# A two-layer vision tower on one core: the first stage by halves of the images, and weight splits moved between other work

## The chip, the cores and the metric

One core of a Trainium2 chip runs the whole program. The metric is the time on the device in microseconds (us); the median of the runs is compared. The engines are TensorE (PE; PEld is its weight load), VectorE (DVE), ScalarE (ACT), GpSimd (POOL) and SyncE (SP), which here only issues DMAs. ScalarE and GpSimd issue DMAs too.

## The reference, cut to what matters

16 images of 96 x 96 are cut into 36 patches of 768 numbers each, 576 tokens in all. Both layers work on D = 192.

```python
xn = rms_norm(patches, g_in);  h = rms_norm(xn @ W_proj.T + b_proj, g_out)
# layer 0, state space; every image is a sequence of 36
x, z = split(layernorm(h) @ W_in.T)                  # 2 x 384
x  = silu(conv(x, 4 taps, causal, per channel) + b_conv)
dt = softplus(x @ W_dt.T + b_dt);  B, C = x @ W_B.T, x @ W_C.T   # 16 states
state = state * exp(dt * A) + (dt * x) * B;  y = sum(state * C)  # along the 36
h += ((y + x * D_skip) * silu(z)) @ W_out.T
# layer 0, experts: softmax router, best of 8, hidden 512, gate/up/down
# layer 1, attention: 12 heads over the 36 tokens of an image
# layer 1, experts: sqrt(softplus) router, best 2 of 8, plus a shared one, hidden 768,
#   silu(min(gate, 10)) * clip(up, -10, 10) @ W2, weights normalised to 1
```

## The kernel before, in words

The code writes one program per engine, and semaphores order them; each engine runs its own instructions in the order written. T = 576 tokens are NT = 6 tiles of TP = 96; a half (TH = 288) is eight images or three tiles. Channels are DC = 3 groups of 128.

**Start.** SP loads the token weights `wp`, the transposed patches `xT` in two halves, `win` and the rest; ScalarE's queue loads the patches again by tokens (`xtok`), of which it sums the squares (L827). TensorE multiplies six token tiles, VectorE scales (`embed`, L1153) and applies the output norm (`rms`, L1163), whose root ScalarE makes (L832, L820, L821). `norm` takes mean and variance of each tile and normalises (L1181), TensorE transposes, ScalarE copies (L844). Twelve in-projections of 288 columns (x, then z) rotate over four PSUM banks; VectorE copies x into a padded image (L1205) and convolves a whole channel group at once in SBUF (L1195, L1197, L1199), ScalarE applies SiLU. `bc` and `time_steps` then make B, C and dt on TensorE; VectorE splits B and C into bf16 parts (L1216 to L1220), and `low_steps`, ScalarE's `ln_exp` and `steps_of` make dt.

**State-space loop.** 24 units (half, channel group, four states) of two scans each. For each scan v TensorE spreads B rows into PSUM (`spread_b`), VectorE multiplies them by dt * x (`drive`, L1247) and scans (L1259); ScalarE makes the decays (L882); GpSimd multiplies the unit's four states by C (L1109) once both scans are done; TensorE sums them three units later (`sum_states`), and VectorE gates every four units (`skip_and_gate`). Product buffers are a ring of WORK = 5.

**Experts.** Tokens are sorted into tiles of 128 slots through DRAM: GpSimd scatters the rows (`sort`), tiles are loaded back, transposed (`turn_x`) and go through gate/up, SiLU (L948), product, split into two bf16 parts (L1362 in layer 0, L1353 and L1358 in layer 1, then L1365 and L1367), `turn_h` and down, in chunks of 256 hidden columns: two a tile in layer 0 (12 tiles), three in layer 1 (5 shared and 16 routed tiles). Each row carries a tag (its place in the output and its weight). `read_tags` (L1336) copies the next tile's tags, `use_tags` (L1343, L1344) moves a tile's tags to where the scatter reads them, and first waits until the scatter of two tiles ago has landed; `made` weights the finished tile (L1326; in layer 0 it first rounds, L1328, then weights, L1330), and GpSimd scatters it (`place`, L1090).

**Weight splits.** Expert weights arrive as f32 and are needed as a high and a low bf16 part. GpSimd's `split(L, e)` makes them in four parts: gate/up and down columns in place (L1054), and two parts that first land in a buffer `land` of two halves (L1062, L1063); `land_used` lets SP load the next landing piece and TensorE use the expert. Layer 0's experts 0 to 4 are split before the loop, 5 and 6 behind it, 7 after the sorting; layer 1's 0 to 6 beside normalisation and attention, 7 and 8 after the second sorting. SP starts layer 1's loads when the out-projection of the state-space part is done. `early` is 6.

## Time and profile before

| | |
|---|---|
| median of 3 runs | 549.67 us (548.42 to 549.85) |
| profiled execution | 547.58 us, span 545.7 us |
| mean granted TensorE clock | 0.887 |
| busy: TensorE / VectorE | 406.8 / 405.9 us |
| busy: GpSimd / ScalarE | 256.0 / 206.4 us |
| instructions | 8384 |

The span runs from the first to the last instruction of the profiled execution; 1.9 us of its time lie around it. Busy shares are of the span. In rows of the trace "idle before" names what ended an engine's wait.

### The profile page before, as it was taken

The numbers are of one execution on the slowest core, as the hardware profiler recorded it, in microseconds if no ns is written. First come the engines' busy times: TensorE is split into PE (matmuls) and PEld (weight loads), VectorE is DVE, ScalarE is ACT, GpSimd is POOL, SyncE is SP. The second block draws the span as 40 slices with busy tenths as digits, with TensorE's granted clock in tenths as the row PEclk, the third lists the DMA queues.
The fourth block names the chain that finished last, engine by engine and source line by source line (L and its number), as shares of the span: only waits on it lengthen the run. The fifth ranks groups of instructions, "written<-read, shape, count | busy, mean of one in ns | idle before, by whom it ended". The sixth has DMA issues, their size and how long they took to land. (4 is left out here: it accounts for less than half of the span.)

```text
span 545.7 us, 8384 instructions
## 1 busy us (share of the span) xinstructions
PE 406.8 (75%) x2553; PEld 269.1 (49%) x2554; DVE 405.9 (74%) x860; ACT 206.4 (38%) x467; POOL 256.0 (47%) x183
## 2 busy tenths in 40 slices
PE   0757964867968762499936989788996799999880
PEld 0734741534536452266625753348663466666550
DVE  0368579999999974177739347787899988888782
ACT  1631346544743011155531612222452345445440
POOL 0069923655655772612247999570269411111120
PEclk9977785999999985599986799897998899999995
DMA  8984560000000035341125653732562121111003
GB/s 213 295 302 163 197 225 1 1 0 1 1 1 1 0 98 204 105 157 54 43 61 154 245 203 94 260 127 70 169 254 84 34 75 35 43 34 34 25 22 105
DMA packets 26945, 57.18 MB, mean 105 GB/s; under 512 B 4592, under 2 KB 15888, under 8 KB 26640
## 3 DMA queue, kind: packets, MB, share of 16 engines
q1 hardware_dynamic: 16208, 42.07, 23.1%
q10 hardware_dynamic: 8400, 9.89, 6.8%
q0 software_dynamic: 2304, 4.80, 2.7%
q8 instruction: 19, 0.31, 0.2%
q14 instruction: 14, 0.11, 0.1%
HBM read 50.10 MB, written 10.42 MB: 111 GB/s over the span
## 5 line engine op out<-in xcount | busy, mean ns | idle before, releaser
L398 PE MATMUL ps<-big 128*128 (+8 forms) x1409 | 264.3, 329 | 71.1 <-DVE big L1259 26.1
L398 PEld LDWEIGHTS ps<-big 128*128 128x128 bf16 (+4 forms) x1409 | 143.9, 114 | 153.8 <-issue 57.1
L1054 POOL TENSOR_TENSOR big<-big 128x1536 bf16<-128x1536 f32 (+3 forms) x34 | 72.4, 2128 | 45.2 <-DMA big<-in_ex 38.9
L1090 POOL DMA_INDIRECT by_token<-big,tag_to x28 | 28.0, 1000 | 129.8 <-DVE big L1326 88.6
L1109 POOL TENSOR_TENSOR big<-big 128x1152 f32<-128x1152 f32 x23 | 60.4, 2626 | 54.4 <-DVE big L1259 54.4
L948 ACT ACTIVATE big<-ps 128x256 f32<-128x256 f32 x87 | 33.3, 383 | 98.5 <-PE ps L398 81.0
L1259 DVE TENSOR_TENSOR_SCAN big<-big,ps 128x576 f32<-128x576 f32 x48 | 65.0, 1353 | 4.3
L398 PE MATMUL ps<-big,ident 128*128 128x288 f32 x192 | 59.4, 438 | 2.0 <-DVE big L1285 2.0
L882 ACT ACTIVATE big<-big,negA 128x280 f32<-128x280 f32 x96 | 42.5, 516 | 30.3 <-DVE big L1259 30.2
L925 ACT ACTIVATE big<-ps 128x512 bf16<-128x512 bf16 x87 | 51.9, 596 | 4.4 <-PE ps L620 4.4
L1063 POOL TENSOR_TENSOR big<-land 64x768 bf16<-64x768 f32 (+1 forms) x34 | 45.3, 1333 | 2.8
L1367 DVE TENSOR_TENSOR big<-big 128x256 bf16<-128x256 f32 x87 | 39.5, 454 | 3.0
L620 PE MATMUL ps<-identb,big 128*128 128x128 bf16 x348 | 34.0, 221 | 7.6 <-DVE big L1367 7.6
L398 PEld LDWEIGHTS ps<-big,ident 128*128 128x128 f32 x192 | 34.6, 198 | 8.5 <-DVE big L1285 2.4
L398 PE MATMUL ps<-xnT,big 96*128 96x288 f32 x96 | 33.5, 522 | 4.1 <-DVE big L1205 4.1
L1247 DVE TENSOR_TENSOR ps<-ps,big 128x576 f32<-128x576 f32 x48 | 35.7, 744 | 0.6 <-PE ps L398 0.4
L620 PEld LDWEIGHTS ps<-identb,big 128*128 128x128 bf16 x348 | 25.1, 98 | 21.7 <-DVE big L1367 9.5
L1077 POOL DMA_INDIRECT sorted<-big,slot x18 | 17.3, 963 | 39.4 <-DVE slot L1423 34.6
L1365 DVE CAST big<-big 128x256 bf16<-128x256 f32 x87 | 31.8, 366 | 5.1 <-PE ps L620 0.9
L1358 DVE SCALAR_TENSOR_TENSOR big<-big 128x256 f32<-128x256 f32 x63 | 32.0, 508 | 2.2
L1353 DVE TENSOR_SCALAR big<-ps 128x256 f32<-128x256 f32 x63 | 26.6, 422 | 6.9 <-ACT big L948 6.4
L398 PEld LDWEIGHTS ps<-xnT,big 96*128 96x128 f32 x96 | 23.7, 252 | 13.2 <-DVE big L1205 5.3
(154 smaller groups left out, 432.6 us busy)
## 6 DMA issues: line engine op xcount, KB each, us to landing
big<-in_ex SPq DMA_DIRECT2D x9, 768.0 KB, 4.7
land<-in_ex SPq DMA_DIRECT2D x18, 384.0 KB, 3.2
big<-in_ex SPq DMA_DIRECT2D x9, 576.0 KB, 5.8
big<-in_ex SPq DMA_DIRECT2D x8, 512.0 KB, 4.3
land<-in_ex SPq DMA_DIRECT2D x16, 256.0 KB, 2.7
big<-sorted ACTq DMA_DIRECT2D x31, 129.0 KB, 2.1
big<-in_ex SPq DMA_DIRECT2D x8, 384.0 KB, 5.4
sorted<-in_blank SPq DMA_DIRECT2D x1, 2709.0 KB, 10.3
```

Of the source, the lines that this page charges most:

```text
L398: return nc.tensor.matmul(o_, l, r, start=start, stop=stop)
L620: last = nc.tensor.transpose(b[:, k, :], t.hb[:, r, k // 2, (k % 2) * P:(k % 2 + 1) * P], identb[:, :])
L882: last = nc.scalar.activation(dA[:, u % DECAY, j, :].rearrange("p (b t) -> p b t", b=HB)[:, :, 1:S], half(dtb[:, c, :], hf).rearrange("p ( ...
L925: nc.scalar.activation(t.hT[:, r].rearrange("p k m -> p (k m)"), ps[:, 2 + r, 0:CHUNK].bitcast(BF16), ACT.Copy).then_inc(sem(f"hT_done{L}" ...
L948: nc.scalar.activation(t.gs[:, r, :], ps[:, r, 0:CHUNK], ACT.Silu).then_inc(sem(f"silu_done{L}"), 1)
L1054: link(PV.tensor_tensor(wpair[L][:, e, lo:hi, 0], wf32[L][:, e, lo:hi], wpair[L][:, e, lo:hi, 1], ALU.subtract))
L1063: PV.tensor_tensor(wflat[L][64:128, e, at:at + lay.b], f[64:128], high[64:128], ALU.subtract).then_inc(sem("land_used"), 1)
L1109: PV.tensor_tensor(w, w, Cb[:, q * QUAD:(q + 1) * QUAD, :], ALU.mult).then_inc(sem("prod_done"), 1)
L1247: V.tensor_tensor(dbx.rearrange("p (j t) -> p j t", j=2), dbx.rearrange("p (j t) -> p j t", j=2), x2, ALU.mult).then_inc(sem("dbx_done"), 1)
L1259: V.tensor_tensor_scan(work[:, u % WORK, j:j + 2].rearrange("p q t -> p (q t)"), dA[:, u % DECAY, j:j + 2].rearrange("p q t -> p (q t)"), ...
L1358: V.scalar_tensor_tensor(t.hf[:, r, :], t.gs[:, r, :], SILU_LIMIT, t.up[:, r, :], ALU.min, ALU.mult).then_inc(sem(f"h_made{L}"), 1)
L1367: V.tensor_tensor(t.hb[:, r, 1, :], t.hf[:, r, :], t.hb[:, r, 0, :], ALU.subtract).then_inc(sem(f"h_split{L}"), 1)
```

## The change

- `xtok` is loaded in halves on SP's queue, each behind its half of `xT`. Squares, input norm, output norm, layer norm, transposes, x projections, padding, convolution, B, C and the first channel group's dt all go by halves. `padded` moves VectorE's copy to ScalarE; the convolution accumulates in PSUM instead of SBUF. The z projections follow all six x projections and use two banks. The splits of B and C and `low_steps`/`steps_of` have four calls instead of three, of which all but the first stand inside the scan loop.
- GpSimd splits layer 0's experts 0 to 2 after the first normalisation, and 3 to 7 inside the state-space loop, one of an expert's four parts behind each of the first twenty multiplies. Nothing is left to split around the sorting.
- Layer 1's first six experts are loaded (gate/up and down columns) at the end of the state-space part, all at once, ahead of the clearing of the sorted rows; their first two parts are split behind layer 0's twelve places, one a place, their landed parts beside attention. The splits ahead of attention wait for the normalised rows instead of the added ones.
- Experts, VectorE: the product is written into the PSUM bank it came from, and cast and subtraction read it there. Layer 1's SiLU is written back to PSUM, its gate/up chunks use three banks instead of two, and TensorE waits for the split of three chunks ago (layer 0: two) instead of for SiLU and clamp or product. In layer 0 the weighting moves from VectorE to ScalarE (`weigh`), two tiles later in ScalarE's order.
- Some semaphores are shared between the two layers instead of one each.

```diff
-SPLIT_EARLY = 5
-SPLIT_MID = 7
+SPLIT_EARLY = 3
...
+        x_banks = [4, 0, 1, 5, 2, 3]
...
+        def gu_bank(L, par, c):
+
+            return (0, 1, 7)[c] if L == 1 else (LAYERS[L].chunks * par + c) % 2
...
+                m = slice(n * (NT // 2), (n + 1) * (NT // 2))
+                sp.dma_start(xtok[:, m, :], a["xtok"][:, m, :]).then_inc(sem(f"ld_xtok{n}"), 16)
...
-            load_experts(1, range(early))
+            for e in range(early):
+                load_whole(1, e)
             clear(1)
+            for e in range(early):
+                load_landing(1, e)
...
+            for hf in range(2):
+                transposes(xn, 0, (hf,))
+                if hf == 0:
+                    pe.wait_ge(sem("ld_win"), 16)
+                pe.wait_ge(sem("tok_y"), 5 + hf)
+                pe.wait_ge(sem("ln_xnT"), hf + 1)
+                for c in range(DC):
+                    in_project(c, hf, x_banks[hf * DC + c])
...
+            def both_halves(m):
+                for k in range(DC):
+                    for hf in range(2):
+                        last = time_steps(m, k, hf)
+                last.then_inc(sem("dt_mm"), 1)
+
+            for n in range(2 * DC):
+                if n < 2:
+                    pe.wait_ge(sem("in_x"), 1 + DC * n)
+                else:
+                    pe.wait_ge(sem("in_z"), n - 1)
+                in_project(DC + n // 2, n % 2, 4 + n % 2)
...
+                if v < 2:
+                    pe.wait_ge(sem("bc_split"), v + 1)
+                    pe.wait_ge(sem("dt_ready"), v + 1)
...
                 if u == 0:
+                    pe.wait_ge(sem("in_z"), 2 * DC)
+                    both_halves(1)
                     spread_b(1)
-                    for k in range(DC):
-                        last = time_steps(2, k)
-                    last.then_inc(sem("dt_mm"), 1)
-                    pe.wait_ge(sem("dt_ready"), 2)
+                    both_halves(2)
+                    pe.wait_ge(sem("dt_ready"), 3)
...
-                    q, r = CH * n + c, (CH * par + c) % 2
+                    q = CH * n + c
                     if c == 0:
                         ge(pe, sem(f"xT_done{L}"), n + 1)
-                    ge(pe, sem(f"silu_done{L}"), q - 1)
-                    ge(pe, sem(f"up_done{L}"), q - 1)
-                    o_ = ps[:, r, 0:2 * CHUNK]
+                    ge(pe, sem(f"h_split{L}"), q - 1 - L)
+                    if L == 1 and isinstance(n, int) and q == 2:
+                        pe.wait_ge(sem("slots"), 2)
+                    o_ = ps[:, gu_bank(L, par, c), 0:2 * CHUNK]
...
+            H = NT // 2
+            for i in range(H):
+                square_in(i)
+            scale_in(0)
+            for i in range(H):
+                scale_out(i)
+                square_in(H + i)
+            deviation(0, 0)
+            scale_in(1)
+            scale_out(H)
+            scale_out(H + 1)
+            scale_out(H + 2)
+            turned(0, 0)
+            deviation(0, 1)
+            for n in range(DC):
+                padded(n)
+            turned(0, 1)
+            x_silu(0)
+            padded(3)
+            x_silu(1)
+            padded(4)
+            padded(5)
+            x_silu(2)
+            for n in range(DC):
+                z_silu(2 * n)
+                z_silu(2 * n + 1)
+                x_silu(DC + n)
...
+                if u < 2:
+                    ln_exp(u + 2)
...
+                def weigh(n, par):
+
+                    act.wait_ge(sem("o_rounded"), n + 1)
+                    nc.scalar.activation(t.ot[:, par, :], rounded[:, par, :], ACT.Copy,
+                                         scale=tag_w[:, par:par + 1]).then_inc(sem("o_done0"), 1)
...
-                        ge(act, sem(f"h_split{L}"), q - 1)
-                        nc.scalar.activation(t.gs[:, r, :], ps[:, r, 0:CHUNK], ACT.Silu).then_inc(sem(f"silu_done{L}"), 1)
+                        if L == 0:
+                            ge(act, sem(f"h_split{L}"), q - 1)
+                        nc.scalar.activation(t.gs[:, r, :] if L == 0 else gate, gate,
+                                             ACT.Silu).then_inc(sem(f"silu_done{L}"), 1)
                         if c == 0 and not (isinstance(n, int) and n == lay.tiles - 1):
                             turned_x(n + 1, 1 - par)
+                        if L == 0 and c == 1 and not (isinstance(n, int) and n < 2):
+                            weigh(n - 2, par)
...
-            split(0, 0)
...
-            for e in range(1, SPLIT_EARLY):
+            pool.wait_ge(sem("ln_xn"), NT)
+            for e in range(SPLIT_EARLY):
...
-            for e in range(SPLIT_EARLY, SPLIT_MID):
-                split(0, e)
+                e = SPLIT_EARLY + u // 4
+                if e < E:
+                    split(0, e, [u % 4])
             sort(0)
-            for e in range(SPLIT_MID, E):
-                split(0, e)
             for n in range(L0.tiles):
                 place(0, n, n % 2)
+                if n < 2 * early:
+                    split(1, n // 2, [n % 2])
             for par in range(2):
...
-            pool.wait_ge(sem("h_new"), 3 * NT)
-            for e in range(SPLIT_ATTN):
+            pool.wait_ge(sem("ln_xn"), 3 * NT)
+            for e in range(early):
+                split(1, e, (2, 3))
+            for e in range(early, SPLIT_ATTN):
...
+            def norm_by_halves(L, update):
+
+                for n in range(2):
+                    at = n * (NT // 2)
+                    for i in range(at, at + NT // 2 + 2):
+                        if i < at + NT // 2:
+                            update(i).then_inc(sem("h_new"), 1)
+                        if at + 1 <= i <= at + NT // 2:
+                            dve.wait_ge(sem("h_new"), NT * L + i)
+                            V.bn_stats(bn[:, i - 1, :], h[:, i - 1, :]).then_inc(sem("bn_done"), 1)
+                        if i >= at + 2:
+                            dve.wait_ge(sem("bn_done"), NT * L + i - 1)
+                            last = V.bn_aggr(mv[:, i - 2, :], bn[:, i - 2, :])
+                    last.then_inc(sem("ln_var"), 1)
+                    dve.wait_ge(sem("ln_rstd"), 2 * L + n + 1)
+                    for i in range(at, at + NT // 2):
+                        normalise(L, i)
...
+            def convolve(n):
+
+
+                hf, c = n // DC, n % DC
+                dve.wait_ge(sem("in_x"), n + 1)
+                ge(dve, sem("xc_ready"), n - 1)
+                cv = ps[:, 6 + n % 2, 0:TH].rearrange("p (b t) -> p b t", b=HB)
...
+            def split_bc(hf):
+                bc, high, mid = ps[0:96, 1 + 2 * hf, 0:TH], half(bcp, hf), half(bcm[64:96], hf)
+                dve.wait_ge(sem("bc_mm"), hf + 1)
+                link(V.tensor_copy(high, bc))
+                link(V.tensor_tensor(bc, bc, high, ALU.subtract))
+                V.tensor_copy(mid, bc[64:96])
+                link(V.tensor_copy(high[32:64], bc[32:64]))
+                V.tensor_tensor(high[64:96], bc[64:96], mid, ALU.subtract).then_inc(sem("bc_split"), 1)
...
                 if v == 0:
+                    low_steps(1)
+                    split_bc(1)
                     steps_of(1)
+                if v == 1:
                     low_steps(2)
                 scan(v)
                 if v == 1:
                     steps_of(2)
+                if v == 2:
+                    low_steps(3)
+                if v == 3:
+                    steps_of(3)
                 if v % 2 == 1 and v // 2 >= NQ + 2 and (v // 2 - 2) % NQ == 0:
                     skip_and_gate((v // 2 - 2) // NQ - 1)
...
-                        dve.wait_ge(sem("o_rounded"), n + 1)
-                        last = V.tensor_scalar(o_, rounded[:, par, :], tag_w[:, par:par + 1], None, ALU.mult)
-                    last.then_inc(sem(f"o_done{L}"), 1)
...
-                        up_ps = ps[:, r, CHUNK:2 * CHUNK]
+                        bank = gu_bank(L, par, c)
+                        gate, up_ps = ps[:, bank, 0:CHUNK], ps[:, bank, CHUNK:2 * CHUNK]
                         dve.wait_ge(sem(f"silu_done{L}"), q + 1)
                         if L == 1:
                             V.tensor_scalar(t.up[:, r, :], up_ps, LIMIT, -LIMIT, ALU.min,
                                             ALU.max).then_inc(sem(f"up_done{L}"), 1)
                             dve.wait_ge(sem(f"up_done{L}"), q + 1)
-                        if L == 1:
-
-                            V.scalar_tensor_tensor(t.hf[:, r, :], t.gs[:, r, :], SILU_LIMIT, t.up[:, r, :], ALU.min,
+
+                            V.scalar_tensor_tensor(up_ps, gate, SILU_LIMIT, t.up[:, r, :], ALU.min,
                                                    ALU.mult).then_inc(sem(f"h_made{L}"), 1)
-                            dve.wait_ge(sem(f"h_made{L}"), q + 1)
                         else:
-                            V.tensor_tensor(t.hf[:, r, :], up_ps, t.gs[:, r, :], ALU.mult).then_inc(sem(f"up_done{L}"), 1)
-                            dve.wait_ge(sem(f"up_done{L}"), q + 1)
+                            V.tensor_tensor(up_ps, up_ps, t.gs[:, r, :], ALU.mult).then_inc(sem(f"h_made{L}"), 1)
+                        dve.wait_ge(sem(f"h_made{L}"), q + 1)
                         ge(dve, sem(f"th_mm{L}"), q - 1)
-                        V.tensor_copy(t.hb[:, r, 0, :], t.hf[:, r, :]).then_inc(sem(f"h_high{L}"), 1)
+                        V.tensor_copy(t.hb[:, r, 0, :], up_ps).then_inc(sem(f"h_high{L}"), 1)
                         dve.wait_ge(sem(f"h_high{L}"), q + 1)
-                        V.tensor_tensor(t.hb[:, r, 1, :], t.hf[:, r, :], t.hb[:, r, 0, :],
+                        V.tensor_tensor(t.hb[:, r, 1, :], up_ps, t.hb[:, r, 0, :],
                                         ALU.subtract).then_inc(sem(f"h_split{L}"), 1)
                         if c == 0:
                             if not (isinstance(n, int) and n <= lay.first):
```

## Rows read from the trace of the kernel before

**Rows 1.** The page's first part: busy time, share of the span and instructions of each engine.
```profile
PE 406.8 (75%) x2553; PEld 269.1 (49%) x2554; DVE 405.9 (74%) x860; ACT 206.4 (38%) x467; POOL 256.0 (47%) x183
```

**Rows 2.** Busy time by stretch: from:to, length, engines, granted clock, DMA share, GB/s.
```profile
0.00:16.00 16.00, 0.00 (x0) 0.01 (x1) 1.53 (x7) 4.52 (x9) 0.20 (x4) 1.00 0.91 230
...
80.00:189.00 109.00, 78.53 (x370) 49.44 (x369) 103.94 (x108) 51.82 (x125) 62.72 (x25) 0.92 0.00 1
...
225.00:283.00 58.00, 50.64 (x406) 31.87 (x404) 38.54 (x132) 27.35 (x60) 15.81 (x17) 0.94 0.25 81
...
432.00:527.00 95.00, 89.29 (x745) 58.28 (x743) 81.57 (x247) 46.97 (x106) 14.43 (x14) 1.00 0.14 40
...
456.60:469.00 12.40, 11.63 (x100) 7.63 (x98) 10.47 (x32) 6.14 (x15) 1.92 (x2) 1.00 0.12 37
```

**Rows 3.** Timeline of the start, ScalarE, TensorE, VectorE: start us, us, engine, line, operation.
```profile
12.77 0.84 ACT L827 ACTIVATE big<-big 96x768 f32<-96x768 f32 x1 [8.57 <-DMA big<-in_xtok]
...
16.50 13.33 PE L398 MATMUL ps<-big 128*96 128x192 f32 x72 [16.50 <-DMA big<-in_xT]
...
61.53 8.90 PE L398 MATMUL ps<-big 128*96 128x288 f32 x36
...
80.00 1.34 DVE L1259 TENSOR_TENSOR_SCAN big<-big,ps 128x576 f32<-128x576 f32 x1
...
89.84 1.35 DVE L1259 TENSOR_TENSOR_SCAN big<-big,ps 128x576 f32<-128x576 f32 x1
```

**Rows 4.** Timeline of VectorE: the six normalisations of three of the four norms.
```profile
198.92 3.85 DVE L1181 TENSOR_SCALAR xn<-h,mv,rstd 96x192 f32<-96x192 f32 x6
...
290.41 9.32 DVE L1181 TENSOR_SCALAR xn<-h,mv,rstd 96x192 f32<-96x192 f32 x6
...
372.99 1.79 DVE L1181 TENSOR_SCALAR xn<-h,mv,rstd 96x192 f32<-96x192 f32 x6
```

**Rows 5.** Timeline of VectorE in layer 1's experts while GpSimd splits.
```profile
409.10 0.42 DVE L1353 TENSOR_SCALAR big<-ps 128x256 f32<-128x256 f32 x1 [0.40 <-ACT big L948]
409.55 2.57 DVE L1358 SCALAR_TENSOR_TENSOR big<-big 128x256 f32<-128x256 f32 x1
...
425.37 1.43 DVE L1336 COPY tags<-big 128x2 f32<-128x2 f32 x1
...
429.81 0.42 DVE L1353 TENSOR_SCALAR big<-ps 128x256 f32<-128x256 f32 x1
```

**Rows 6.** Groups by line and shape: count, busy us, mean ns, idle before.
```profile
L1259 DVE TENSOR_TENSOR_SCAN big<-big,ps 128x576 f32<-128x576 f32 x48 | 65.0, 1353 | 4.3
L1109 POOL TENSOR_TENSOR big<-big 128x1152 f32<-128x1152 f32 x23 | 60.4, 2626 | 54.4 <-DVE big L1259 54.4
...
L1247 DVE TENSOR_TENSOR ps<-ps,big 128x576 f32<-128x576 f32 x48 | 35.7, 744 | 0.6 <-PE ps L398 0.4
```

**Rows 7.** Timeline of GpSimd behind the loop: the parts of layer 0's splits.
```profile
186.55 3.45 POOL L1054 TENSOR_TENSOR big<-big 128x1024 bf16<-128x1024 f32 x2
...
198.23 0.61 POOL L1062 TENSOR_SCALAR big<-land 64x512 bf16<-64x512 bf16 x1
198.92 1.04 POOL L1063 TENSOR_TENSOR big<-land 64x512 bf16<-64x512 f32 x1
```

**Rows 8.** DMA issues at 189:232 (KB, us to landing), and L910 at 386:412.
```profile
big<-sorted ACTq DMA_DIRECT2D x4, 129.0 KB, 2.1
...
DMA to landing us min/median/max: 2.0/7.0/9.6
```

**Rows 9.** Timeline of layer 0's experts, GpSimd and VectorE.
```profile
269.07 0.96 POOL L1090 DMA_INDIRECT by_token<-big,tag_to  x1 [2.77 <-DVE big L1330]
...
271.48 0.15 DVE L1343 COPY tag_w<-tags 128x1 f32<-128x1 f32 x1 [0.45 <-DMA by_token<-big,tag_to]
...
272.80 0.96 POOL L1090 DMA_INDIRECT by_token<-big,tag_to  x1 [2.77 <-DVE big L1330]
...
281.36 0.96 POOL L1090 DMA_INDIRECT by_token<-big,tag_to  x1 [0.30 <-issue]
```

251 lines of the change are left out of this document (122 added, 129 removed).

## The prediction

> **What bounds the kernel now.** I read the page's first part first [rows 1]: no engine is busy for more than three quarters of the span, so a total decides nothing and each stage has to be read alone. The table by stage [rows 2] says who binds. In the state-space loop (80 to 189) VectorE is busy 103.9 of 109 us, GpSimd 62.7, and nothing moves by DMA. In the experts of layer 0 (225 to 283) TensorE is busy 50.6 of 58, in the steady part of layer 1 (432 to 527) 89.3 of 95 at full clock.
>
> Then the timeline by engine. Before the first scan all is one chain: the squares start when the whole token matrix is in (12.77), the token product at 16.5, the step projections at 61.5, the first scan at 80.0, and the scans come evenly only from about 89.8 [rows 3]. The pattern that most of this change turns on: VectorE instructions get long beside GpSimd's splits. Six normalisations take 1.79 us with GpSimd idle, 3.85 beside the end of one split, and 9.32 beside back-to-back splits [rows 4]. In layer 1 a 128x256 multiply takes 2.57 us at 409.55, where the clamp before it, which reads PSUM, keeps its 0.42 [rows 5]. In the loop the scan (1353 ns) and the drive (744 ns), each with one operand in PSUM, keep an even pace beside GpSimd's 2626 ns multiply [rows 6].
>
> **The change, part by part.** All sums are against the profiled execution, 547.6 us (span 545.7 and 1.9 around it); the median is 2.1 above it.
>
> *Start to steady scans: -20 us.* Token weights and half of xT are 1.44 MB at the head of one queue. At the 230 GB/s of the first 16 us [rows 2] and 2 us of latency (an estimate) they are there at about 8.5, where xtok's 1.7 MB competed before: TensorE starts near 9 instead of 16.5 and, at its 13.3 us [rows 3], ends near 22.5. Half of xtok lands near 12, the other near 18. ScalarE now sets the order: three squares of 0.84 [rows 3], then a square of the second half behind each of three output norms (four short instructions, about 1 us together, an estimate), so the first half's deviation is out near 22 and the last output norm near 27. The first half's transposed copy stands behind those on ScalarE, so the x projection starts near 27.5. A projection is 4 records, of 0.25 us each at the pace of 61.5 [rows 3], about double on the low clock after a pause: both halves of x near 37. A convolution half is four 288-wide instructions at about 0.46 (the 576-wide drive is 0.74), so six take 11.5 and end near 42, beside the six z projections that end near 43. B, C and the first steps of half 0 are 12 records, 3 us: 46.5. Behind that lie the low step, five small splits, ln and exp, the first decays, and (on VectorE between drive and scan) the whole of the same for half 1: about 9 us. First scan near 56 instead of 80.0. Of these 24 us I give back 4: two more calls of the steps stand between the first scans, and TensorE waits for the third before it spreads the C rows. Ends: -14 (low clock throughout) and -25.
>
> *Splits in the loop: +1.* GpSimd has one multiply per unit (2.63) and for twenty units a quarter split. The gate and down parts are 3.45 together, a landed part is 0.61 and 1.04 [rows 7], so an expert is about 7.2 with gaps, and four units ask 4 x 2.7 + 7.2 = 18.0 us. VectorE's four units are 4 x 2 x (0.744 + 1.353) = 16.8, plus a gate of about 0.9: 17.7. GpSimd falls behind by 0.3 to 1.2 us per four units; the ring of five product buffers lets it be about 6 late, and the last three multiplies have no split behind them. If splits beside scans run 20% longer it costs 5. Range 0 to +5.
>
> *Nothing on GpSimd behind the loop: -2.* The six normalisations go from 3.85 to 1.79 [rows 4]. Range -3 to -1.
>
> *Weights of layer 1 early: +4.* Six experts' gate and down parts, 8 MB, and 2.7 MB of clearing now leave SP's queue at the end of the loop and run beside the sorting scatter and the first row loads. A load of sorted rows took 2.1 us in the quiet stage and 7.0 (up to 9.6) beside such a backlog [rows 8]. Range 0 to +10.
>
> *Layer 0 experts: +10.* Here is the price of the change. The period of 3.73 us is a ring: place at 269.07; VectorE, idle for 0.45, copies the tags at 271.48, when its DMA is down; then the next tile's tags, the rounding, the weighting; and place again at 272.80 [rows 9]. Now a split of layer 1 follows each place: 1536 wide, some 2.7 us, or 1152 wide, 2.1 (estimates from the 3.45 for 1024 and 768 wide). It starts 1.1 after the place, so it still runs when the tags are copied at +2.4. A 128x2 tag copy took 1.43 us beside a split [rows 5]; the tile's other copy in the ring takes 0.15 [rows 9]. So VectorE gets through the tags at about +3.8 or +3.3; rounding, and the weighting now on ScalarE behind a SiLU, add 1.2. Period about 5.0 and 4.5 instead of 3.73: 10 tiles x 1.0 = +10. The new wait ahead of gate and up, for the split of two chunks ago, is one that the turn behind it has anyway: 0. If the tag copies pass, the whole is 0; if the weighting also holds ScalarE's copies of turned rows, +14.
>
> *Tail of layer 0: +2.6.* Place 11 came 0.3 us behind place 10 [rows 9]; now a 1536-wide part lies between. Range 0 to +3.
>
> *Normalisation ahead of attention: -7.5.* GpSimd waits for the normalised rows: 9.32 to 1.79 [rows 4]. The projections behind are unchanged. Range -8 to -6.
>
> *Attention: -1.5.* Twelve parts fewer run beside it; TensorE and VectorE bind by turns. Range -3 to 0.
>
> *Layer 1: -9.* Four chunk intervals from 409.10 to 429.81 took 20.7 us [rows 5]; at the steady pace of six chunks in 12.4 us [rows 2] they take 8.3. All four VectorE instructions of a chunk now touch PSUM and have at most one operand in SBUF, so they should keep their lengths: -12.4. The tag copies remain: some five meet a split, up to 1.5 us each, half of it in slack: +3.5. In the steady state the third bank buys nothing, since TensorE is busy 11.6 of 12.4; VectorE has 10.5, and a cast from PSUM instead of SBUF (0.42, as the clamp, for about 0.3) brings it to some 11.3, still under the pace. Range -13 to -4.
>
> The Trainium skill, "SBUF — State Buffer", section "Who interferes with whom", says that GpSimd and VectorE share one pair of ports as an exclusive lock, which a VectorE instruction with two SBUF inputs, or a copy, cast or tensor_scalar in a two-port mode, has to take, and one with at most one SBUF input outside these modes has not. The trace agrees in the clamp's 0.42 and the multiply's 2.57 us. The rule speaks for the PSUM operands and against splits under the tag copies.
>
> Sum: -20 + 1 - 2 + 4 + 10 + 2.6 - 7.5 - 1.5 - 9 = -22.4. From 547.6 that is 525.2, and as a median 527.
>
> **Rivals.** *The tags pass (0.20).* If so small a copy takes no exclusive turn, the ring stays at 3.73 and the time is 517. For it: one case of 1.43 us is thin, and no 128x1 copy met a split. Against it: that one case.
>
> *The halves do not come apart (0.15).* TensorE does all six token tiles before any transpose, and ScalarE's norms of half 1 stand ahead of half 0's copy. If the low clock also holds from 25 to 50, only the earlier loads and the absent splits pay, about 11 us: 536.
>
> *GpSimd becomes the loop's bound, slower than before (0.04).* If a quarter split and a scan excluded each other, each of twenty units would cost 2 x 1.353 + 2.63 + 1.8 = 7.1 instead of 4.4: +54, and 527 becomes 580. The place is TensorE's wait for the product ahead of the next B rows; it decides from a unit of 5.6 us on. Against it: scans take 1353 beside a multiply that reads the same memory [rows 6].
>
> *What is gained is given back by waits elsewhere (0.03):* within 0.3% of 550, if start and layer 1 yield their weak ends and all costs their strong ones.
>
> **How the numbers follow.** The forecast has 0.58, with a range of its own of 520 to 535: its terms move by 3 to 6 each and partly cancel. The range goes from free tags with a better start (512) to halves that stay together with full congestion (543). Faster by over 0.3% (1.6 us, about what a measurement here can tell from no change) is all but the last two rivals: 0.93; same 0.02, slower 0.05.
>
> **What the profile would show.** First scan at 54 to 60; splits between multiplies in the loop, and scans still of 1353; places in layer 0 some 4.5 to 5.0 apart, with tag copies of over 1 us; normalisations of 1.8 us ahead of attention; no chunk of over 2.5 us on VectorE in layer 1. Wrong would be: a first scan after 66, units of over 4.7 us in the loop, or a period of 3.7 in layer 0.

## The result, and the profile after

Before 549.04 us (median of 4, 548.27 to 549.85), after 530.92 us (median of 4, 529.88 to 532.56): ratio 0.967, 95% interval 0.964 to 0.971. The profiled execution of the changed kernel took 530.16 us (span 528.3) against 547.58 (span 545.7). The forecast was 527.0, its range 512 to 543. One of the runs below was slow (532.1 us, with the single tag copies) and is left out of its kernel's median.

The page's first part, as in [rows 1]:

```profile
PE 390.0 (74%) x2525; PEld 259.7 (49%) x2554; DVE 381.6 (72%) x862; ACT 214.1 (41%) x492; POOL 249.3 (47%) x183
```

VectorE's 24.3 us less are the largest change of a total, and again they do not say where the time went. The stretches that answer to those of [rows 2] (from:to, length, engines, granted clock, DMA share, GB/s), and that between the loop and layer 0's first tile:

```profile
0.00:16.00 16.00, 6.25 (x25) 5.81 (x27) 1.52 (x7) 4.47 (x9) 0.20 (x4) 1.00 0.91 261
77.60:175.00 97.40, 75.08 (x348) 47.94 (x348) 92.56 (x98) 42.04 (x100) 84.86 (x50) 0.94 0.13 41
225.00:283.00 58.00, 46.27 (x370) 30.00 (x377) 38.26 (x111) 28.63 (x66) 34.17 (x21) 0.95 0.13 37
...
194.00:218.00 24.00, 0.61 (x4) 0.34 (x4) 1.03 (x6) 0.17 (x1) 5.69 (x6) 0.50 0.94 366
```

TensorE now has 6.25 us of work in the first 16 where it had none. In the loop VectorE is as full as before (95%), and GpSimd went from 58% to 87% without becoming the bound. In the middle of layer 0 TensorE fell from 50.6 to 46.3 busy of 58, so something else sets the pace there. In the last row nothing computes while the DMA engines are 94% busy. The loop's groups of [rows 6] keep their lengths:

```profile
L1368 DVE TENSOR_TENSOR_SCAN big<-big,ps 128x576 f32<-128x576 f32 x48 | 64.9, 1352 | 5.2 <-ACT big L949 1.0
L1190 POOL TENSOR_TENSOR big<-big 128x1152 f32<-128x1152 f32 x23 | 60.3, 2623 | 24.5 <-ACT big L962 10.9 <-DVE big L1368 8.9 <-issue 3.2
L1356 DVE TENSOR_TENSOR ps<-ps,big 128x576 f32<-128x576 f32 x48 | 35.8, 745 | 4.9 <-PE ps L417 4.8
```

The timeline of the start (start us, us, engine, line, operation, what ended the idle time before it):

```profile
9.74 14.13 PE L417 MATMUL ps<-big 128*96 128x192 f32 x72 [9.74 <-DMA big<-in_xT]
...
12.68 0.84 ACT L851 ACTIVATE big<-big 96x768 f32<-96x768 f32 x1 [9.25 <-DMA big<-in_xtok]
...
19.09 0.84 ACT L851 ACTIVATE big<-big 96x768 f32<-96x768 f32 x1 [1.41 <-DMA big<-in_xtok]
...
29.90 5.54 PE L417 MATMUL ps<-xnT,big 96*128 96x288 f32 x12 [3.44 <-ACT xnT L871]
...
48.81 0.52 DVE L1330 TENSOR_SCALAR big<-ps,bdt 128x288 f32<-128x288 f32 x1 [1.64 <-PE ps L417]
...
57.40 1.35 DVE L1368 TENSOR_TENSOR_SCAN big<-big,ps 128x576 f32<-128x576 f32 x1
...
68.11 0.68 ACT L935 ACTIVATE big<-big 128x576 f32<-128x576 f32 x1 [2.13 <-DVE big L1330]
...
69.86 2.16 PE L417 MATMUL ps<-big 96*128 96x288 bf16 x10 [5.20 <-ACT big L962]
...
71.10 0.77 DVE L1356 TENSOR_TENSOR ps<-ps,big 128x576 f32<-128x576 f32 x1 [3.02 <-PE ps L417]
...
74.06 2.63 DVE L1341 TENSOR_TENSOR big<-big 128x576 f32<-128x576 f32 x1
...
77.59 1.35 DVE L1368 TENSOR_TENSOR_SCAN big<-big,ps 128x576 f32<-128x576 f32 x1
```

The first scan comes at 57.4 instead of 80.0 [rows 3], but the fifth only 14.4 us earlier (77.59 against 91.95). The rows from 68.11 on show why: ScalarE's exp of the last part waits for VectorE, its copies of C stand behind it, TensorE's B rows wait 5.20 us for those, VectorE 3.02 for TensorE; then a two-input SBUF multiply takes 2.63 us beside GpSimd (0.76 where none ran beside it). The kernel before has the same long multiply between its first and fifth scan, so it is no part of what is given back:

```profile
84.20 2.62 DVE L1232 TENSOR_TENSOR big<-big 128x576 f32<-128x576 f32 x1
```

The normalisations, answering to [rows 4]:

```profile
183.97 1.79 DVE L1250 TENSOR_SCALAR xn<-h,mv,rstd 96x192 f32<-96x192 f32 x6
...
295.94 1.79 DVE L1250 TENSOR_SCALAR xn<-h,mv,rstd 96x192 f32<-96x192 f32 x6
...
368.18 1.80 DVE L1250 TENSOR_SCALAR xn<-h,mv,rstd 96x192 f32<-96x192 f32 x6
```

Layer 0's first tile, and one turn of its ring of tiles, answering to [rows 9]: placement, split, tag copies, rounding, weighting, placement.

```profile
217.19 0.61 PE L611 MATMUL ps<-identb,big 128*128 128x128 bf16 x4 [25.51 <-DMA big<-sorted]
...
262.44 0.97 POOL L1173 DMA_INDIRECT by_token<-big,tag_to  x1 [1.55 <-ACT big L1000]
...
263.44 2.76 POOL L1137 TENSOR_TENSOR big<-big 128x1536 bf16<-128x1536 f32 x1
...
264.87 0.15 DVE L1451 COPY tag_w<-tags 128x1 f32<-128x1 f32 x1 [1.05 <-DMA by_token<-big,tag_to]
...
265.12 1.11 DVE L1458 COPY tags<-big 128x2 f32<-128x2 f32 x1
...
266.14 0.34 DVE L1444 CAST big<-ps 128x192 bf16<-128x192 f32 x1
...
266.52 0.45 ACT L1000 ACTIVATE big<-big,tag_w 128x192 f32<-128x192 bf16 x1 [2.01 <-DVE big L1444]
...
267.74 0.98 POOL L1173 DMA_INDIRECT by_token<-big,tag_to  x1 [1.54 <-ACT big L1000]
```

The DMA issues of 182 to 232, answering to [rows 8] (KB each, median us to landing):

```profile
big<-in_ex SPq DMA_DIRECT2D x6, 768.0 KB, 10.8
big<-in_ex SPq DMA_DIRECT2D x6, 576.0 KB, 12.3
sorted<-in_blank SPq DMA_DIRECT2D x1, 2709.0 KB, 26.1
```

Layer 1 beside splits, answering to [rows 5]: the chunks keep their 0.42, only the tag copy is long.

```profile
408.36 0.42 DVE L1477 CAST big<-ps 128x256 bf16<-128x256 f32 x1
408.82 0.42 DVE L1479 TENSOR_TENSOR big<-ps,big 128x256 bf16<-128x256 f32 x1
409.16 1.02 DVE L1458 COPY tags<-big 128x2 f32<-128x2 f32 x1
410.10 0.41 DVE L1467 TENSOR_SCALAR big<-ps 128x256 f32<-128x256 f32 x1
```

### The profile page after: what moved, and what is told of

It reads as the page before. It is cut to its first block, busy times and chain, and to the rows that moved or that the text cites. A ratio compares the mean times of both kernels' runs of the same rounds, so it can differ in the third digit from the quotient of the medians.

```text
span 528.3 us, 8260 instructions
## 1 busy us (share of the span) xinstructions
PE 390.0 (74%) x2525; PEld 259.7 (49%) x2554; DVE 381.6 (72%) x862; ACT 214.1 (41%) x492; POOL 249.3 (47%) x183
## 4 chain that ended last, share of the span: by engine, by line
DVE 24%; PE 18%; DMA 10%; issue 8%; ACT 2%; POOL 2%; ACTq 1%; DVEq 1%; SPq 0%; POOLq 0%
PE ps L417 16%; DMA by_token<-big,tag_to 5%; DVE big L1477 4%; DVE ps L1471 4%; DVE big L1467 3%; DMA big<-sorted 2%; DVE big L1617 2%; DVE big L1479 2%; DMA big<-in_krow 1%; DMA sorted<-big,slot 1%; ACT big L1000 1%; POOL sorted L1160 1%; PE ps L644 1%; DVE big L1610 1%; DMA big<-by_token 1%
## 5 line engine op out<-in xcount | busy, mean ns | idle before, releaser
L417 PE MATMUL ps<-big 128*128 (+9 forms) x1381 | 261.0, 328 | 75.0 <-DVE big L1368 23.6
L1137 POOL TENSOR_TENSOR big<-big 128x1536 bf16<-128x1536 f32 (+3 forms) x34 | 71.3, 2096 | 27.5 <-DMA big<-in_ex 20.2
L1190 POOL TENSOR_TENSOR big<-big 128x1152 f32<-128x1152 f32 x23 | 60.3, 2623 | 24.5 <-ACT big L962 10.9
L1368 DVE TENSOR_TENSOR_SCAN big<-big,ps 128x576 f32<-128x576 f32 x48 | 64.9, 1352 | 5.2 <-ACT big L949 1.0
L994 ACT ACTIVATE big<-ps 128x512 bf16<-128x512 bf16 x87 | 51.8, 595 | 5.8 <-PE ps L644 5.7
L1025 ACT ACTIVATE ps<-ps 128x256 f32<-128x256 f32 x63 | 23.2, 368 | 65.0 <-PE ps L417 58.2
L1146 POOL TENSOR_TENSOR big<-land 64x768 bf16<-64x768 f32 (+1 forms) x34 | 43.0, 1266 | 2.8
L1477 DVE CAST big<-ps 128x256 bf16<-128x256 f32 x87 | 36.9, 424 | 4.3
L1479 DVE TENSOR_TENSOR big<-ps,big 128x256 bf16<-128x256 f32 x87 | 36.9, 424 | 3.0
L644 PE MATMUL ps<-identb,big 128*128 128x128 bf16 x348 | 34.1, 221 | 0.6 <-DVE big L1479 0.5
L611 PE MATMUL ps<-identb,big 128*128 128x128 bf16 x132 | 13.4, 227 | 25.6 <-DMA big<-sorted 25.5
L983 ACT ACTIVATE big<-ps 128x512 bf16<-128x512 bf16 x33 | 19.6, 594 | 30.1 <-PE ps L611 30.0
L417 PE MATMUL ps<-xnT,big 96*128 96x288 f32 x96 | 26.6, 439 | 4.9 <-ACT xnT L871 4.3
L1145 POOL TENSOR_SCALAR big<-land 64x768 bf16<-64x768 bf16 (+1 forms) x34 | 25.1, 739 | 10.1 <-DMA land<-in_ex 4.8
## 6 DMA issues: line engine op xcount, KB each, us to landing
sorted<-in_blank SPq DMA_DIRECT2D x1, 2709.0 KB, 26.1
```

Source lines behind the costliest of these rows:

```text
L417: return nc.tensor.matmul(o_, l, r, start=start, stop=stop)
L644: last = nc.tensor.transpose(b[:, k, :], t.hb[:, r, k // 2, (k % 2) * P:(k % 2 + 1) * P], identb[:, :])
L994: nc.scalar.activation(t.hT[:, r].rearrange("p k m -> p (k m)"), ps[:, 2 + r, 0:CHUNK].bitcast(BF16), ACT.Copy).then_inc(sem(f"hT_done{L}" ...
L1137: link(PV.tensor_tensor(wpair[L][:, e, lo:hi, 0], wf32[L][:, e, lo:hi], wpair[L][:, e, lo:hi, 1], ALU.subtract))
L1146: PV.tensor_tensor(wflat[L][64:128, e, at:at + lay.b], f[64:128], high[64:128], ALU.subtract).then_inc(sem("land_used"), 1)
L1190: PV.tensor_tensor(w, w, Cb[:, q * QUAD:(q + 1) * QUAD, :], ALU.mult).then_inc(sem("prod_done"), 1)
```

## The experiments

Twelve runs: eleven variants of the changed kernel, and the changed kernel again. "Before" was 549.9 us beside the first four, 553.0 beside the second and 549.3 beside the last, so a run is set against the ratio 0.967 of the changed kernel, or 0.965 for its repetition beside the last four, and above all by its steps within one profile. The changed kernel itself was not run beside the second four, and their ratios say more than their steps: late clearing gains 10 us by its ratio, 7.6 by the medians and 7.1 in its step. The steps in us, each from one event to the next:

| kernel | median us | ratio [95%] | to first scan | to loop's last product | to first scatter | to layer 0's first tile | to its last placement | to layer 1's scatter | to the end |
|---|---|---|---|---|---|---|---|---|---|
| before | 549.0 | 1 | 80.0 | 109.0 | 24.5 | 10.9 | 56.9 | 109.6 | 154.8 |
| changed | 530.9 | 0.967 [0.964, 0.971] | 57.4 | 117.5 | 19.7 | 22.6 | 69.8 | 98.2 | 143.1 |
| changed, again | 531.9 | 0.965 [0.960, 0.970] | 59.3 | 117.3 | 19.8 | 22.2 | 70.9 | 97.4 | 143.4 |
| no splits in ring | 526.6 | 0.957 [0.952, 0.961] | 60.0 | 117.4 | 21.5 | 21.4 | 59.7 | 101.6 | 142.9 |
| loads paced | 538.1 | 0.975 [0.968, 0.982] | 59.0 | 117.3 | 19.8 | 10.8 | 86.7 | 99.9 | 143.1 |
| single tag copies | 524.7 | 0.959 [0.952, 0.967] | 58.5 | 117.5 | 19.7 | 21.8 | 64.8 | 96.8 | 141.7 |
| product in SBUF | 540.7 | 0.982 [0.977, 0.987] | 59.4 | 117.3 | 21.5 | 21.1 | 70.6 | 98.1 | 151.7 |
| weighting on VectorE | 527.9 | 0.954 [0.948, 0.961] | 59.1 | 117.3 | 21.5 | 21.2 | 67.2 | 98.0 | 142.6 |
| C copies first | 530.5 | 0.961 [0.954, 0.969] | 61.4 | 114.4 | 19.7 | 21.8 | 69.1 | 96.8 | 143.5 |
| late clearing | 523.4 | 0.948 [0.942, 0.955] | 57.9 | 117.2 | 19.8 | 15.4 | 69.9 | 97.9 | 143.3 |
| rounding first | 522.9 | 0.948 [0.941, 0.955] | 59.6 | 116.7 | 21.5 | 22.3 | 59.5 | 97.7 | 143.3 |
| halves together | 534.5 | 0.973 [0.966, 0.979] | 59.8 | 117.2 | 21.5 | 21.1 | 70.1 | 98.4 | 143.3 |
| four edits | 512.9 | 0.932 [0.928, 0.937] | 59.2 | 114.6 | 19.7 | 15.4 | 61.8 | 99.0 | 141.8 |
| four edits, paced | 515.0 | 0.936 [0.931, 0.941] | 57.7 | 114.2 | 19.7 | 10.7 | 66.1 | 99.0 | 141.8 |

**No splits in the ring.** In GpSimd's placement loop of layer 0:

```diff
                 place(0, n, n % 2)
-                if n < 2 * early:
-                    split(1, n // 2, [n % 2])
```

> The changed kernel without layer-1 splits on GpSimd inside layer 0's ring of tiles: the two parts of each early expert are split in attention with the rest. Theory (the ring's period is set by VectorE instructions that stand still while a GpSimd split runs): the places of layer 0 come every 3.7 us again instead of 4.67 and 5.3, the last place moves from 287.0 to about 274 and the time falls by 11 to 13 us, to about 519. Rival (the ring is slower because of the new operand places in PSUM and the weighting on ScalarE, not because of the splits): the period stays at 5 and the time at 531. Second rival (the splits, now in attention, hold up GpSimd before layer 1): the ring gains 12 us and the stretch from attention to layer 1 gives back 5 or more.

The ring took 59.7 us instead of 69.8, and attention gave back 3.4 (101.6 for 98.2). The theory holds for the ring and the second rival for a third of the gain: beside attention the same parts cost time too. The time, 526.6, stays 7.6 us over the forecast of 519; 4.4 of these lie in this profile's start and in the step behind the loop (60.0 for 57.4, 21.5 for 19.7), which the edit does not touch. The first rival is dead: the PSUM operands and ScalarE's weighting alone leave 59.7 against the 56.9 of before.

**Loads paced.**

```diff
             for e in range(early):
+                sp.wait_ge(sem("tx_mm0"), 2 * e + 2)
                 load_whole(1, e)
```

> The changed kernel with the early weight loads of layer 1 paced: each early expert's pair of DMAs is issued by SyncE only once two more tiles of layer 0 have been transposed, in place of all of them ahead of layer 0's scatter. Theory (the scatter and the first row load stand behind 8 MB of weight traffic): the first row load of layer 0 takes some 2 to 3 us instead of 10.4, the first tile is transposed at about 207 instead of 217.2, and the time falls by 8 to 10 us, to about 522; the splits in the ring still find their weights. Rival (what is taken out at the head comes back in the ring, where each row load now stands beside a fresh pair of weight transfers and each split waits for its own): the first tile gains 10 us, the last place 3 or less, the time 528 or more.

The head gained the 11.8 us and the ring lost 16.9. The rival's direction, with another mechanism: neither rows nor weights are late, but the placements' landing. It took 4.2 us (median) instead of 2.3, and VectorE's tag copy waits for it:

```profile
273.14 0.15 DVE L1452 COPY tag_w<-tags 128x1 f32<-128x1 f32 x1 [4.73 <-DMA by_token<-big,tag_to]
...
275.08 0.98 POOL L1174 DMA_INDIRECT by_token<-big,tag_to  x1 [5.16 <-ACT big L1001]
```

**Single tag copies.**

```diff
-    V.tensor_copy(tags[:, par, :], t.xt[:, par, ROW:TAGGED].bitcast(F32)).then_inc(...)
+    V.tensor_copy(tags[:, par, 0:1], tag[:, 0:1])
+    V.tensor_copy(tags[:, par, 1:2], tag[:, 1:2]).then_inc(...)
```

> The changed kernel with the copy of the two tag values of a tile (one 128x2 VectorE copy, both layers) written as two copies of one value each. Theory (only the 128x2 copy stands still beside a split; the 128x1 copies that follow it in the same split took 0.14 to 0.15 us): the two copies take 0.3 us together, layer 0's period falls from 4.67 and 5.3 to about 4.2 and 4.6, the last place from 287.0 to about 280, and with 0.8 us in layer 1 the time falls by 6 to 8 us, to about 524. Rival (the 128x2 copy is only the first in line, and whichever copy comes first in a split waits): the first single copy takes 0.5 to 1.1 us, nothing is gained, 531. Second rival (GpSimd itself sets the period, by split and place one after another): the copies are short, the idle time goes into GpSimd's wait for the weighted tile or is gone, and the time falls by 3 or less.

The theory, with 5.0 us in the ring and 1.4 in layer 1. All four copies pass a split that runs from 252.07 to 254.83:

```profile
252.07 2.76 POOL L1137 TENSOR_TENSOR big<-big 128x1536 bf16<-128x1536 f32 x1
253.43 0.15 DVE L1451 COPY tag_w<-tags 128x1 f32<-128x1 f32 x1 [0.90 <-DMA by_token<-big,tag_to]
...
253.78 0.15 DVE L1459 COPY tags<-big 128x1 f32<-128x1 f32 x1
```

**Product in SBUF, layer 1.**

```diff
-    V.scalar_tensor_tensor(up_ps, gate, SILU_LIMIT, t.up[:, r, :], ...)
+    V.scalar_tensor_tensor(t.hf[:, r, :], gate, SILU_LIMIT, t.up[:, r, :], ...)
```

and the copy and the subtraction behind it read the same buffer.

> The changed kernel with the product of gate and up in layer 1 written to SBUF again, so that the copy to bf16 and the subtraction of each chunk read SBUF; the gate stays in PSUM. Theory (with the operands in SBUF these two stand still beside GpSimd's splits, with one in PSUM they don't): beside the splits single copies or subtractions take 1 to 3 us where they took 0.42, the last split and the last tile of layer 1 come later, and the time rises by 8 to 11 us, to about 540. Rival (layer 1's gain came from the third bank pair and the gate that stays in PSUM, so that PE no longer waits for the chunk): the time rises by less than 3.

The last step rose by 8.6 us, of the 11.7 that the change took off it. The product, which still reads PSUM, keeps 0.42; the two behind it do not:

```profile
405.99 0.42 DVE L1472 SCALAR_TENSOR_TENSOR big<-ps,big 128x256 f32<-128x256 f32 x1
406.45 2.08 DVE L1479 CAST big<-big 128x256 bf16<-128x256 f32 x1
408.56 2.29 DVE L1481 TENSOR_TENSOR big<-big 128x256 bf16<-128x256 f32 x1
```

**Weighting on VectorE, layer 0.**

```diff
     V.tensor_copy(rounded[:, par, :], out_ps).then_inc(sem("o_rounded"), 1)
+    dve.wait_ge(sem("o_rounded"), n + 1)
+    V.tensor_scalar(o_, rounded[:, par, :], tag_w[:, par:par + 1], None, ALU.mult).then_inc(...)
```

> The changed kernel with the weighting of layer 0's rounded tiles back on VectorE, straight behind the rounding. In the changed kernel's trace a placement starts 0.77 us after the 0.45 us weighting on ScalarE ends (266.52 to 267.74), in the kernel before 0.28 us after one of 0.32 us on VectorE. Theory (a tile's period in layer 0 is a closed chain: placement, its landing 2.4 us, the tag copies, rounding, weighting, next placement): each period falls by some 0.6 us, the last placement comes 6 to 7 us earlier and the time falls by 5 to 7 us, to about 525. Rival (VectorE's extra 0.32 us delays the chunks and PE, which take up the gain): the time falls by less than 2.

The ring gained 2.6 us, not 6 to 7. The time does not settle it: the ratio would give 7 us, the medians 3, and the spans of the two profiles differ by 1.4 (526.9 and 528.3). The part of the theory that failed is the hand-over from ScalarE: the weighting on VectorE ends at 263.00 and the placement starts at 263.76, again 0.76 later.

```profile
262.68 0.32 DVE L1442 TENSOR_SCALAR big<-big,tag_w 128x192 f32<-128x192 bf16 x1
...
263.76 0.97 POOL L1169 DMA_INDIRECT by_token<-big,tag_to  x1 [1.41 <-DVE big L1442]
```

In the run without splits the same hand-over, from ScalarE, takes 0.28 (251.59 + 0.46 to 252.33). So the 0.48 belong to a placement that follows a split on GpSimd, whichever engine releases it. It need not be a split: layer 0's first placement, which follows the scatter of the sorted rows 28 us earlier, starts 0.77 after its input too (235.16 in the run without splits), and the next one 0.28. What the late starts have in common is that GpSimd's instruction before was not a placement.

**C copies first.** ScalarE's exp and ln of the last part move behind unit 1's copies of C:

```diff
-                if u < 2:
-                    ln_exp(u + 2)
+                if u == 0:
+                    ln_exp(2)
...
+                if u == 1:
+                    ln_exp(3)
```

> The changed kernel with ScalarE's copies of C for the second unit put ahead of the last part's exp and ln. In the changed kernel's trace these copies wait until 69.41 behind an exp that itself waits 2.13 us for VectorE, PE's B rows for the fourth scan wait for them 5.20 us, and VectorE's drive waits 3.02 us at 71.10. Theory (the 6 us of the start that are given back between the first scan and the fifth are this order on ScalarE and the 2.63 us multiplication beside GpSimd): the fifth scan comes 3 us earlier, counted from the first, and the time falls by 2.5 to 3.5 us, to about 528. Rival (the exp and ln of the last part come later by as much, and the fifth scan waits for its time steps in place of its drive): the fifth scan and the time stay within 1 us.

From the first to the fifth scan 17.1 us instead of 20.2, and the loop's step 114.4 instead of 117.5: the theory, by 3.1 us. The median does not settle it: in this run's profile the second half of the tokens landed at 21.5 and the first scan came at 61.4.

**Late clearing.**

```diff
-            clear(1)
             for e in range(early):
                 load_landing(1, e)
+            clear(1)
```

> The changed kernel with the clearing of layer 1's sorted rows (2.7 MB, 13 us alone) issued behind the landing pieces again, in attention, and not ahead of layer 0's scatter. Theory (the first row load of layer 0, 10.4 us, stands behind what is left of 8 MB of weights and this 2.7 MB): 2.7 MB at some 410 GB/s are 6.6 us, so the first tile is transposed 5 to 7 us earlier, counted from the first scatter, the ring behind it keeps its period, and the time falls by 5 to 7 us, to about 525. Rival (in attention the clearing lands too late for layer 1's scatter, or is in the way of the landing pieces): layer 0 gains as much and the scatter of layer 1 gives it back, the time stays at 531.

The theory: the first tile comes 15.4 us behind the scatter instead of 22.6, nothing behind it changes, and the time is 523.4.

**Rounding first.** In VectorE's chunk of layer 0, `made(n - 2)` moves from behind `use_tags(n - 1)` and `read_tags(n + 1)` to ahead of them.

> The changed kernel with VectorE's rounding of the tile before last, in layer 0, put ahead of the copies that wait for an earlier placement's landing (use of the next tile's tags), and nothing else moved; the copies still stand still beside the splits. Theory (a period of layer 0 is the closed chain placement 0.97, landing 2.43 after its start, tag copies 0.25, blocked copy 1.11 or 0.42, rounding 0.34, weighting and hand-over 1.2, which make 5.3 and 4.7): the landing and the copies leave the chain, the period falls to what GpSimd needs for placement, split and hand-over, some 4.0 to 4.3, the last placement comes 7 to 10 us earlier and the time falls by 6 to 9, to about 523. Rival (with the chain gone the chunks on VectorE and ScalarE, or the placement after next, which waits for the same landing, bound the period within 0.3 us of the old one): the time falls by less than 3.

The ring took 59.5 us instead of 69.8, as much as taking the splits out, with the splits still in it. Nine of eleven placements are 3.95 or 4.04 apart (the other two 4.77 and 4.29), and every other one now waits for GpSimd itself; the copy still stands still for 1.11 us, in cover:

```profile
260.24 2.76 POOL L1137 TENSOR_TENSOR big<-big 128x1536 bf16<-128x1536 f32 x1
261.93 1.11 DVE L1458 COPY tags<-big 128x2 f32<-128x2 f32 x1
...
263.28 0.98 POOL L1173 DMA_INDIRECT by_token<-big,tag_to  x1 [0.28 <-POOL big L1137]
```

**Halves together.** On TensorE:

```diff
             for hf in range(2):
                 transposes(xn, 0, (hf,))
+            for hf in range(2):
                 if hf == 0:
+                    pe.wait_ge(sem("ln_xnT"), 2)
```

and ScalarE copies the second half's transposed rows ahead of the first evacuations.

> The changed kernel with the two halves of the images kept together at one place: PE transposes both halves before its first projection, and that projection waits for both. All else (token loads and squares by halves, PSUM places of the convolution, evacuations on ScalarE, B and C rows by halves) stays. Theory (the start's gain is the distance between the halves, since the first half's convolutions begin while the second is still being normalised): the first projection starts at some 37 in place of 29.9, the first scan comes 6 to 7 us later and the time rises by 5 to 7 us, to about 536. Rival (the gain is in the evacuations on ScalarE and the shorter convolutions, and the second half sets the first scan anyway through ScalarE's order): the first scan comes less than 3 us later.

The rival. The first projection starts at 33.25, 14.3 us after the second half of the tokens is there (18.91), and the first scan 40.9 after it. In all twelve other profiles of the changed kernel and its variants that projection starts 10.8 us after the same event, be it at 19.09 or at 21.47, and the first scan 38.2 to 39.9. So keeping the halves together costs 3.5 us at the projection and 1.0 to 2.7 at the scan, and the median rises by 2.5, which the intervals (0.966 to 0.979 against 0.960 to 0.970) do not tell from nothing. The twelve equal distances show more: the first half's projection already waits for the second half's load, since ScalarE takes a square of the second half ahead of each next output norm of the first.

**The changed kernel again.**

> The changed kernel as it is, on the chip of the next two, so that they can be set against it: the same 0.967 of the kernel before within its interval, about 531 us. No theory expects another value; it shows how far the chips and the start of a run differ.

531.9 us and 0.965. Its first scan came at 59.3, 1.9 later than in the first profile, 0.9 of it because the second half of the tokens landed later (20.02). Over all thirteen profiles the first scan lies between 57.4 and 61.4.

**The four edits**, and the four edits with paced loads:

> Four edits of the earlier runs together, on the changed kernel: the clearing of layer 1's rows issued late, the tag copies one value each, the rounding ahead of the copies that wait for a landing with the weighting on VectorE again, and ScalarE's copies of C ahead of the last exp and ln. Theory (first tile 7 us earlier by the clearing, ring 10 us shorter and then bound by GpSimd's placement and split at 4.0 a tile, start 3 us): the gains of the three places add, since they lie one behind the other, 19 to 22 us, about 510. Rival (with the chain gone the single tag copies and the weighting add nothing, and layer 1's norms wait for weights and landing that come no earlier): 12 to 16 us, about 517.

> The four edits together, and the early experts' weight loads paced through layer 0 as in the second run (each pair behind two more transposed tiles). In that run the head gained 11 us and the ring lost 17, because each placement's landing took 4.2 us in place of 2.3 and stood in the chain. Theory (that chain is gone, so late landings are covered): the head gains some 4 us more than by the late clearing alone, the ring loses less than 2, and the time is 2 to 4 us under that of the four edits alone. Rival (a landing of 4 us or a row load beside the weights still bounds a period, by the wait of a tile's tags for the placement two tiles before): the ring loses 5 or more and the time is over that of the four edits alone.

512.9 us, 19.0 under the changed kernel on the same chip and at the theory's lower end: 2.7 in the loop, 6.8 at the head, 9.1 in the ring, 1.6 in layer 1, less 1.7 in attention. The ring's 61.8 are 2.3 more than with the rounding first alone, because the weighting on VectorE now meets the split:

```profile
250.20 2.76 POOL L1135 TENSOR_TENSOR big<-big 128x1536 bf16<-128x1536 f32 x1
251.62 1.46 DVE L1444 TENSOR_SCALAR big<-big,tag_w 128x192 f32<-128x192 bf16 x1
...
253.84 0.98 POOL L1171 DMA_INDIRECT by_token<-big,tag_to  x1 [0.89 <-DVE big L1444]
```

Three edits, with the weighting left on ScalarE, would by these rows be some 2 us better; that was not tried. Pacing moved 4.6 us out of the head and put 4.2 into the ring: no gain, and nearer to the rival (5 or more in the ring) than to the theory (less than 2). Placements still wait for late landings (3.99 us in the median, 6.31 the longest).

## Why the prediction was right, and where not

In us, against the kernel before; minus is time saved.

| step | predicted | profile | its evidence |
|---|---|---|---|
| start to steady scans | -20 | -14.4 | first scan -22.6, given back 8.2 |
| splits in the loop | +1 | +0.2 | scans 1352, drives 745 |
| behind the loop | -2 | -4.8 | 19.0 us earlier in all at the slots |
| first row load | +4 | +11.7 | first tile 7.3 earlier in all |
| ring and tail of layer 0 | +12.6 | +13.0 | last placement 5.6 later in all |
| norm ahead of attention | -7.5 | -8.2 | 2.6 earlier at the first scores |
| attention, norm | -1.5 | -3.2 | 5.8 earlier at layer 1's first clamp |
| layer 1 | -9 | -11.7 | end 17.4 earlier |

The total missed by 5.0 us (-22.4 against -17.4), made of two misses on one side and several small ones on the other.

*Start.* The first scan, foretold at 56, came at 57.4. By milestones within the two traces its 22.6 us are 6.8 of an earlier token product (9.74 for 16.50), 2.3 to the first projection, 8.7 from there to VectorE's first work on B, C or the steps (48.81; 66.59 before) and 4.8 to the scan. The step that failed is "Of these 24 us I give back 4": it was 8.2, and 3.1 of them are ScalarE's order, as the run with the C copies first shows. The working named TensorE's wait for the third call of the steps, not ScalarE's copies behind the fourth. The other 5.1 were not taken apart. The 57.4 are also the earliest of thirteen first scans: in the repetition the fifth scan comes 12.4 us ahead of the kernel before, not 14.4.

*The halves.* The rival that they do not come apart was priced at 9 us of a gain of 20. It is half true: ScalarE ties the first half to the second half's load, as the equal 10.8 us show, and holding them together on TensorE too costs 1.0 to 2.7 more. Most of the gain lies in the earlier loads and the shorter pieces, which stay. How the 8.7 and 4.8 us divide between the evacuations on ScalarE, the convolution in PSUM and the half-size steps was not separated.

*Behind the loop.* Of the 4.8, 2.06 are the normalisations, 0.81 the last product (1.36 for 2.17), and the rest is luck: VectorE waited 1.94 us for the routing product in the kernel before and not at all in this profile. The granted clock of the step was 0.84 here and 0.73 there; the five variants that took 21.5 us over it lack this part (0.75 to 0.76). Some 0.7 of the 1.8 us buy nothing: from the last product to layer 0's first tile the kernels with the changed kernel's loads took 41.5 to 42.3 (four, scatter 19.7 to 19.8 in) and 42.6 to 43.8 (five, scatter 21.5 in), 1.1 apart in the mean where the scatters are 1.8 apart. The backlog of DMA sets that end.

*First row load.* This term was mis-sized beyond its range of 0 to +10. Two transfers came late. The last scatter landed 5.8 us after its issue (200.89 to 206.69) instead of 2.45 and released the row load, which took 10.4 us (206.71 to 217.14) instead of 2.1. Behind the 8 MB of weights and 2.7 of clearing stand two landing pieces (0.8 MB); 11.8 MB that leave SyncE from 182.89 on need 32 us at the 366 GB/s of 194 to 218, so they are down near 215, and the clearing did land at 189.25 + 26.1 = 215.4. The working priced a load beside such a backlog by its own length [rows 8] and never asked when the backlog ends. The variants bear that out: in the five with the later scatter its last two landings were held (with the rounding first the last three are at 207.80, 215.97 and 217.11) and the row load behind them took only 2.3 to 2.9 us, so that the first tile came at 219 to 220. Which small transfer is held changes; the end of the backlog does not. Late clearing takes 7.1 us off, pacing the rest.

*Ring.* Right in mechanism; in size partly by luck. The two turns came 5.30 and 4.66 apart where 5.0 and 4.5 were reckoned, but the working took 3.73 for every turn before, and the ten before placement 11 took 40.1 us, since three of them were long (4.16, 5.31, 4.40). The ten turns now take 51.2: +11.1 for the +10, +2.8 for the tail's +2.6, and 0.9 less from the first tile to the first placement. The turn above is 2.43 to the landing, 0.25, 1.02 for the copy that stands still to the split's end, 0.38 and 0.45 for rounding and weighting, 0.77 to the placement: 5.30, against 3.73 of [rows 9]. The 1.57 are 0.94 for the copy, 0.49 for a placement behind a split, 0.13 for the weighting on ScalarE. The working had the first and put the second down to ScalarE. The rival "the tags pass" is refuted for two values and true for one. The Trainium skill, "SBUF — State Buffer", section "Who interferes with whom", lets a copy in a two-port mode take the exclusive lock; the 1.11 us of the 128x2 copy agree with it, and the 0.15 of the 128x1 copies inside the same split show that they need none.

*Norm ahead of attention.* Right in size by luck. The normalisations fell from 9.32 to 1.79 as reasoned, but the first projection came only 5.4 us sooner behind the last placement (13.4 for 18.8). TensorE's 32 products of the identity (`warm`, whose result nobody uses) end at 298.8, a microsecond after the norm is done at 297.7, and stand ahead of the transposes; then comes a wait of 0.59 for the last of attention's small loads, issued after the last placement. The step that the sentence "The projections behind are unchanged" put at nothing gave the other 2.9, with a granted clock of 1.00 in place of 0.80:

```profile
300.14 14.79 PE L398 MATMUL ps<-xnT,big 96*128 96x288 f32 x48
...
300.42 11.91 PE L417 MATMUL ps<-xnT,big 96*128 96x288 f32 x48 [0.59 <-DMA big<-in_krow]
```

All thirteen profiles have these 11.9 us at 1.00; no run took the clock apart from the norm.

*Layer 1.* As reasoned: no chunk instruction is over 0.43, and the run with the product in SBUF brings 8.6 of the 11.7 back. The other 3 (third bank, SiLU in PSUM, fewer parts to split) were not separated. *GpSimd as the loop's bound* had 0.04 and is refuted: 84.9 of 97.4 us busy, and a loop that pays 0.2.

## What to carry to other kernels

A stage whose period is a closed chain through a DMA's landing pays in full for everything that enters the chain and nothing for what is beside it: look for what can be put ahead of the wait before taking work away (rounding ahead of the tag copies was worth as much as all splits). A prefetch of many megabytes is not free because its engine is idle: set the time at which its last byte lands against the time of the next small load that somebody waits for. Where the first use of a value is moved forward, read the in-order queue of every engine that feeds it, up to the point where the pattern is steady.

## What the runs showed of the hardware

- A placement by GpSimd starts 0.28 us after its input is ready when GpSimd's instruction before was a placement too, and 0.75 to 0.79 after it when that was a split or another scatter, even one that ended 28 us earlier, whether ScalarE or VectorE releases it. Where the split ends later than that (every other turn of the run with the rounding first), the placement starts 0.28 behind the split.
- A VectorE weighting with bf16 and f32 in SBUF (128x192) takes 0.32 us with GpSimd idle; beside a split it lasts to the split's end (0.40 to 1.46 in the four edits, 2.87 once with paced loads). A rounding that reads PSUM keeps 0.34 to 0.36.
- The same step, from the loop's last product to the scatter, took 19.7 to 19.8 us in eight profiles and 21.5 in five, with no edit near it; TensorE's granted clock over it was 0.83 to 0.84 in the eight and 0.75 to 0.76 in the five.
- Small transfers behind a backlog on another queue: a row load of 129 KB took 10.4 us instead of 2.1, a scatter's landing 5.8 instead of 2.45, a placement's 4.2 instead of 2.3 beside 1.3 MB of weights. The Trainium skill, "DMA: Bandwidth & Descriptors", section "Queues, rings and completion order", has each DMA engine take turns between its queues by whole packets; the traces show the lengths, not the turns.
